# A two-block mixture-of-experts stage put into one block, with expert tiles taken from a growing queue and their first weights fetched per tile on ScalarE

**Profiler page.** The page is one execution under the profiler, slowest core; times in us unless marked ns, Lnnn a source line. Parts: engine busy times, 40 slices in busy tenths (PEclk is TensorE's granted clock), DMA queues, the critical chain, the costliest instruction groups (busy, mean ns, idle before and its releaser), DMA issues. The chain is left out here.

```text
span 4541.9 us, 47421 instructions
## 1 busy us (share of the span) xinstructions
PE 2760.5 (61%) x12379; PEld 2178.5 (48%) x12379; DVE 2106.8 (46%) x3862; ACT 1140.7 (25%) x2893; POOL 2595.1 (57%) x2731
## 2 busy tenths in 40 slices
PE   5333433433333343344558899958777777768998
PEld 4333333333333333334447644446666666656665
DVE  7322222224222222224635344458888888873444
ACT  6111111110100111112324322234444444424222
POOL 6677777776777777774520142057777777751000
PEclk9655656655555655666679999978888888876999
DMA  4422222222222122223233365344444444430000
GB/s 130 90 53 53 53 53 53 53 53 73 53 53 53 53 53 53 53 53 95 76 119 105 105 216 195 162 146 139 135 140 138 137 140 137 138 119 22 16 16 24
DMA packets 200821, 409.75 MB, mean 90 GB/s; under 512 B 51763, under 2 KB 125123, under 8 KB 193636
## 3 DMA queue, kind: packets, MB, share of 16 engines
q0 software_dynamic: 102016, 246.46, 20.1%
q1 hardware_dynamic: 84868, 153.14, 9.6%
q10 hardware_dynamic: 13664, 6.91, 0.6%
HBM read 305.56 MB, written 104.44 MB: 90 GB/s over the span
## 5 line engine op out<-in xcount | busy, mean ns | idle before, releaser
L722 POOL DMA_INDIRECT ring<-t_gcn,idx x1564 | 1476.5, 944 | 515.6 <-issue 476.0
L783 PE MATMUL psum<-ring,big 128*128 x3328 | 756.0, 420 | 1226.9 <-SPq L730 1216.3
L783 PEld LDWEIGHTS psum<-ring,big 128*128 128x128 f32 x3328 | 704.8, 323 | 1278.1 <-issue 1278.1
L1612 POOL DMA_INDIRECT xs_ring<-t_msg,idx x832 | 797.6, 959 | 380.3 <-issue 249.2
L808 DVE TENSOR_TENSOR big<-big,psum 128x1024 f32 x208 | 254.0, 1221 | 1448.0 <-PE psum L783 1447.2
L749 ACT COPY psum<-zero_sum 128x1024 f32<-128x1024 f32 x208 | 211.0, 1015 | 1761.1 <-DVE big L808 1743.1
L1745 PE MATMUL psum<-xs_ring,a_hot 128*128 128x264 f32 x1456 | 405.9, 439 | 0.0
L1745 PEld LDWEIGHTS psum<-xs_ring,a_hot 128*128 128x128 f32 x1456 | 329.4, 226 | 74.5
L1499 PE MATMUL psum<-big,a_xnt 128*128 128x512 f32 x784 | 355.1, 596 | 0.5 <-ACT a_xnt L1471 0.5
L1404 POOL DMA_INDIRECT a_back<-t_y,m_addr x98 | 97.9, 999 | 438.5 <-POOLq L1208 279.6
L220 DVE TENSOR_TENSOR big<-dloc,psum 128x1024 f32<-128x1024 f32 x208 | 252.4, 1214 | 4.3 <-PEq L702 4.3
(11 more groups left out here) (424 smaller groups left out, 4290.2 us busy)
## 6 DMA issues: line engine op xcount, KB each, us to landing
t_msg<-a_rows SPq DMA_DIRECT2D x49, 1056.0 KB, 3.9
a_near<-t_near SPq DMA_DIRECT2D x52, 512.0 KB, 4.3
ring<-t_gcn,idx POOLq DMA_INDIRECT x1564, 2.5
m_xin<-t_tok SPq DMA_DIRECT2D x105, 128.0 KB, 2.1
t_y<-m_yb SPq DMA_DIRECT2D x105, 128.0 KB, 2.0
xs_ring<-t_msg,idx POOLq DMA_INDIRECT x832
xs_ring<-in_x SPq DMA_DIRECT2D x7, 896.0 KB, 11.9
t_xs<-xs_ring SPq DMA_DIRECT2D x7, 896.0 KB, 6.4
```

What stands on the lines that cost most here:

```text
L722: g.indirect_dma_start(out=ring[:, p % HALF_RING * 8 + j, :], out_offset=None, in_=t_gcn[conv], in_offset=bass.IndirectOffsetOnAxis(ap=idx ...
L783: m = t.matmul(opened[:, bass.ds(to[j], ROW_BYTES)].bitcast(F32), hot[q % 2][:, j, :], ring_bytes[:, bass.ds(at[j], ROW_BYTES)].bitcast(F3 ...
L1612: g.indirect_dma_start(out=ring[:, slot, :, :].rearrange("p h c -> p (h c)"), out_offset=None, in_=t_msg, in_offset=bass.IndirectOffsetOnA ...
```

**Timings so far.**

- runs: 4547.61, 4541.72, 4548.05 us (median 4547.61)
- span of the profiled execution: 4541.9 us
- busy over the span: PE 2760.5 us (61%), DVE 2106.8 (46%), ACT 1140.7 (25%), POOL 2595.1 (57%)
- routing block: from 2104.9 us to 2317.9 us
- expert block: from 2317.9 us to 2587 us
- DMA: 409.75 MB, mean 90 GB/s

**Task.**

```python
edge_index = jnp.stack([src, dst])
x = x + _L0_gnn_ref(_layernorm(x), W1, b1, W2, b2, edge_index)        # two graph convolutions
x = x + _L0_ffn_ref(_layernorm(x)[None], router_w, w1, b1, w2, b2)[0] # mixture of experts
x = x + _L1_gnn_ref(...)   # graph attention
x = x + _L1_ffn_ref(...)   # second mixture

# _L0_ffn_ref, per token, 8 experts of 256 -> 256 -> 256, the best two taken
logits = tokens @ router_w.T
rw, re = top_k(softmax(logits), 2)
rw = rw / rw.sum(-1)
out = tokens
for e in range(8):
    h = gelu(tokens @ w1[e] + b1[e])       # exact gelu
    out = out + combine[:, e] * (h @ w2[e] + b2[e])
```

**Change tried.** The two blocks become one. Nodes of groups 0 to 2 are mapped, and groups 0 and 1 routed, before the loop over the slots starts; the rest of the node work, the routing of groups 2 to 6, the score pieces and the addresses stand inside that loop, at slots given by the tables `QUEUED`, `SECTION`, `ROUTED`, `LOADS`, `SCORES` and `MOVES`. `QUEUED` is [0, 7, 21, 35, 49, 63, 77, 105]: a group that is routed gives its section of the queue, tiles already full, of whichever expert; the last section takes what is left. So the order of the tiles is no longer by expert, and every address is moved in the end from the queue's order (`readdress`, three operations over 128 x 784 elements, seven times). The square root becomes integer and product steps on DVE (`moments`), the softmax becomes a difference of two logits with one Tanh at the end, and the residual is scaled on ACT by one Identity activation per node tile (`residual`) instead of an addition on DVE. Seven copies of the zero tile are written at the start.

In the experts, `w1` tiles are now the stationary operand (four matmuls of 128 moving columns per slot, in place of two of 256), so the hidden layer comes out already turned: the second pair of transposes (L1261) and its copy (L1300) go, and the bias goes into the Gelu activation (two of 128 x 128 in place of DVE's addition and one of 128 x 256). The turned tile has one PSUM buffer instead of two. `w1` is no longer held whole: a copy `t_w1` with 2 KB per partition is made in DRAM during the first convolution (two transfers on ACT's queue), and each slot's 256 KB is fetched into one of four buffers (WB), begun by ACT. Register batches are of seven slots.

```diff
 FINAL = slice(17, 33)
 LINK = P + 1
-RS = NT + 1
+RS = 64
 SLOTS = (2 * NPAD + EXPERTS * (P - 1)) // P
-S0 = RS * EXPERTS
+S0 = RS * (EXPERTS - 1) + NT + 1
...
+                                if q == HEADS:
+                                    for k in range(KD):
+                                        a.dma_start(t_w1[:, :, k, :], m_w1[:, k * P:(k + 1) * P, :]).then_inc(s_same.sem, 16)
...
-                    top1, top2, total = (sb(f"m_{k}", [P, GT], F32, ph) for k in ("top1", "top2", "total"))
-                    taken = sb("m_taken", [P, EXPERTS, GT + 1], F32, ph)
...
-                    begun = sb("m_begun", [1, SLOTS], F32, ph)
-                    s_scaled, s_turned, s_evened, s_mapped, s_summed, s_const = (
-                        sig(f"s_r_{k}") for k in ("scaled", "turned", "evened", "mapped", "summed", "const"))
...
+            XB, YB, WB, PIECE = 6, 4, 4, 512
+            STORE = XB + 4
+            PIECES = KD * TYPES * D // PIECE
+            QUEUED = [0] + [2 * GT * g - GT for g in range(1, NG)] + [SLOTS]
+            SECTION = [sum(QUEUED[s + 1] <= i for s in range(NG)) for i in range(SLOTS)]
+            LOADS = QUEUED[4] + 4
+            ROUTED = {GT + 1: 2, **{QUEUED[s] + 13: s + 2 for s in range(1, NG - 2)}}
+            ALL_CHOSEN = QUEUED[5] + 1
+            LINKS = QUEUED[4]
+            MOVES = QUEUED[6] + 2
+            SCORES = QUEUED[5] + 7
...
+                def batch(engine, regs, table, i):
+                    if i % GT == 0:
+                        engine.wait_ge(s_table.sem, s_table.base + SECTION[i] + 1)
+                        engine.load(regs, where[0:1, table, i // GT, 0:GT])
+
+                def norm_at(i):
+
+                    if i < GT:
+                        return 2 * GT + i
+                    j = i - QUEUED[SECTION[i]] - 4 if i < SLOTS else GT
+                    return (SECTION[i] + 2) * GT + j if 0 <= j < GT and SECTION[i] + 2 < NG else None
+
+                def projected_after(i):
+
+                    if i < GT:
+                        return 3 * GT + i
+                    g, j = (SECTION[i] + 3, i - QUEUED[SECTION[i]]) if i < SLOTS else (NG, 0)
+                    return g * GT + j // 2 if g < NG and j % 2 else None
+
+                def upright_after(i):
+
+                    return projected_after(i + 1)
+
...
+                        for i in range(SLOTS + STORE):
+                            if i < SLOTS:
+                                if i in QUEUED:
+                                    g = SECTION[i]
+                                    sp.wait_ge(s_sent[g % 2].sem, s_sent[g % 2].base + 32 * GT * (g // 2 + 1))
+                                    if g == NG - 1:
+                                        sp.wait_ge(s_pad.sem, s_pad.base + 16 * EXPERTS)
+                                        sp.wait_ge(s_out.sem, s_out.base + 16 * GT)
+                                batch(sp, from_of, 0, i)
+                                if i >= XB:
+                                    sp.wait_ge(s_turned.sem, s_turned.base + i - XB + 1)
+                                sp.dma_start(xin[i % XB][:], tok_tiles[sp.snap(from_of[i % GT], min_val=0, max_val=EXPERTS * RS - 1)]
+                                             ).then_inc(s_xin[i % XB].sem, 16)
+                            if i == LOADS:
+                                sp.wait_ge(s_mapped.sem, s_mapped.base + NT)
+                                for m, a in enumerate((a_src, a_dst)):
+                                    sp.dma_start(attn[:, m, :], a.rearrange("h d o -> (h d o)").unsqueeze(0).to_broadcast([P, D])).then_inc(s_in.sem, 16)
+                            if LOADS < i <= LOADS + PIECES:
+                                k, q = divmod(i - LOADS - 1, PIECES // KD)
...
+                        def fetch_w1(i):
+                            batch(a, w1_of, 1, i)
+                            if i >= WB:
+                                a.wait_ge(s_up.sem, s_up.base + i - WB + 1)
+                            a.dma_start(w1[i % WB][:], t_w1[a.snap(w1_of[i % GT], min_val=0, max_val=EXPERTS - 1)]
+                                        ).then_inc(s_w1[i % WB].sem, 16)
...
+                        def bend(i):
+                            batch(a, bias_of, 1, i)
+                            a.wait_ge(s_up.sem, s_up.base + i + 1)
+                            if i >= 3:
+                                a.wait_ge(s_down.sem, s_down.base + i - 2)
+                            e = a.snap(bias_of[i % GT], min_val=0, max_val=EXPERTS - 1)
+                            for c in range(KD):
+                                m = a.activation(ht[i % 3][:, c * P:(c + 1) * P], ps[1 + i % 2][:, c * P:(c + 1) * P], ACT.Gelu,
+                                                 bias=b1c[:, e, c:c + 1])
+                            m.then_inc(s_gelu.sem, 1)
+
+                        for n in range(2 * GT):
+                            even_node(n)
+                        for g in range(2):
+                            for n in range(g * GT, (g + 1) * GT):
+                                even_flip(n)
+                            for n in range(g * GT, (g + 1) * GT):
+                                residual(n)
+                            for n in range((g + 2) * GT, (g + 3) * GT if g == 0 else 3 * GT + 1):
...
+                        for i in range(SLOTS + 1):
+                            if i == ALL_CHOSEN:
+                                a.wait_ge(s_lead.sem, s_lead.base + NG)
+                                a.activation(lead[:], lead[:], ACT.Tanh, scale=0.5).then_inc(s_tanh.sem, 1)
+                            if i == 0:
+                                for k in range(WB - 1):
+                                    fetch_w1(k)
+                            if i < SLOTS:
+                                even(i)
+                            if i >= 1:
+                                bend(i - 1)
+                            if i + WB - 1 < SLOTS:
+                                fetch_w1(i + WB - 1)
+                            n = upright_after(i)
+                            if n is not None:
+                                even_node(n)
+                            if norm_at(i) is not None:
+                                residual(norm_at(i))
+                                even_flip(norm_at(i))
...
+                        def up(i):
+                            t.wait_ge(s_even.sem, s_even.base + i + 1)
+                            t.wait_ge(s_w1[i % WB].sem, s_w1[i % WB].base + i // WB * 16 + 16)
+                            if i >= 2:
+                                t.wait_ge(s_gelu.sem, s_gelu.base + i - 1)
...
+                        def down(i):
+                            batch(t, down_of, 1, i)
...
+                        for i in range(SLOTS + 2):
+                            if i < SLOTS:
+                                turn(i)
+                            if 1 <= i <= SLOTS:
+                                up(i - 1)
+                            if i >= 2:
+                                down(i - 2)
+                            if projected_after(i) is not None:
+                                project(projected_after(i))
+                            if upright_after(i) is not None:
+                                upright(upright_after(i))
+                            if norm_at(i) is not None:
+                                flip(norm_at(i))
+                            if i and norm_at(i - 1) is not None:
+                                logits(norm_at(i - 1))
+                            if i - 1 in ROUTED:
+                                ranks(ROUTED[i - 1])
...
+                        def moments(g):
+                            w = slice(g * GT, (g + 1) * GT)
+                            me, mo_, ve, vo = (bn6[:, w, k] for k in (1, 4, 2, 5))
+                            mean_g, tmp_g, rstd_g = mean[:, w], lntmp[:, w], rstd[:, w]
+                            settle()
...
+                            settle()
+                            v.tensor_scalar(root_i[:], rstd_g.bitcast(I32), 1, None, ALU.arith_shift_right).then_inc(c.sem, c.up())
+                            settle()
+                            v.tensor_scalar(root_i[:], root_i[:], -1.0, float(0x5F3759DF), ALU.mult, ALU.add).then_inc(c.sem, c.up())
+                            settle()
+                            root = root_i[:].bitcast(F32)
+                            for k in range(3):
+                                v.tensor_tensor(tmp_g, root, root, ALU.mult).then_inc(c.sem, c.up())
+                                settle()
+                                v.scalar_tensor_tensor(tmp_g, tmp_g, -0.5, rstd_g, ALU.mult, ALU.mult).then_inc(c.sem, c.up())
+                                settle()
+                                v.scalar_tensor_tensor(rstd_g if k == 2 else root, tmp_g, 1.5, root, ALU.add, ALU.mult).then_inc(c.sem, c.up())
+                                settle()
```

(54 more changed lines are left out.)

898 lines of the change are left out of this document (407 added, 491 removed).

**Forecast.** A latency-bound routing block (PE and DVE alternating) precedes a PE-bound expert block. Merged terms sum to 364 us at full clock, plus 20 for the clock: 384 against 482, so 4547.6 - 98 = 4450 us; range 4405 to 4500.

**Outcome.**

| | before | after |
|---|---|---|
| median (lowest to highest) | 4546.15 (4541.72 to 4548.05), 4 runs | 4446.84 (4444.83 to 4449.35), 4 runs |
| span of the profiled execution | 4541.9 | 4442.9 |
| the two blocks, now one | 2104.9 to 2587 | 2108.7 to 2488.8 |

What follows compares the result with a forecast made beforehand.

Steps and rivals of the forecast that it cites:

- The turn and the register batches: Expert slots on PE: a turn falls from 2.16 to 1.97 us; 28 batch loads become 15 on PE.
- The start: Before the slot loop: group 1's addresses at 58 us after the block's start, slot 0 ending at 65.4.
- The copy `t_w1`: Weight copy in DRAM during a convolution that POOL's issue paces: cost 0, at most 3 us.
- Slots 1 to 6, section 5, section 6 and the tail: Four stretches of the merged block, put at 25, 42.6, 65 and 6 us at full clock.
- Section 5's wait: SP waits at slot 77 for the last scatter and pads; PE stops at slot 75, 13 us of stall.
- DVE term of +6: Section 6: DVE paces six slots with score steps and wide steps, 3.4 us against 1.97, adding 6 us.
- Sections 1 to 4: Fourteen slots each: 41 us three times, 37 for section 4, 160 in sum, with DVE's work hidden.
- The clock term of 20: PE's granted clock in the loop taken as 0.88, adding 20 us to the full-clock sum (bounds 5 and 40).
- A: Rival for the merged loop: the clock holds and the waits overlap, 4420 us; chance 0.15.
- B: Rival: the ring of weight fetches paces turns at 2.8 us, about 50 us more, 4500 us; chance 0.11.
- C: Rival in sections 1 to 4: PE and DVE wait on each other in 35 node slots, 4485 us; chance 0.14.
- D: Rival: low clock, mean about 0.65 or below in the loop, slower than before, up to 4641 us; chance 0.04.

**Why the prediction was right, and where its terms were not.**

- **The turn and the register batches** held: 1.98 for 1.97, and the run with the turned experts alone took 37 us off where these terms give 39.
- **The start** held: group 1's addresses came at 2165.3, 56.6 us after the block's start (58 forecast), and slot 1 after 66.4 (65.4; up to 68.8 in the other runs), with PE's clock at 0.69. **The copy `t_w1`** stays unpriced: the block begins 3.8 us later than before, over the bound of 3, but in the runs that all have this copy it begins between 2105.1 and 2110.1, and there is one trace without it.
- **Slots 1 to 6, section 5, section 6 and the tail** held within 0.5 us each. Section 5's wait is 10 us above a turn (13 forecast), and slots of 2.7 to 4.4 us ahead of it make the rest. In section 6 the DVE term of +6 was right: moving the scores away took 5 us off.
- **Sections 1 to 4 were mis-sized.** The step that failed is "the flip of a group's first tile waits for `moments` ... against 2.2 that PE still has: 2.2". I let `moments` start on an idle DVE, and only the flip wait for it. In sections 2 and 3 it starts behind `queue` and a register batch, in sections 1 to 3 `upright` waits for it too, and in section 4 the links and a late store stand ahead as well; so the four gaps are 22 us above 2.8 a slot, not 9. Section 4, forecast as the shortest at 37 since it has no maps, became the longest at 45.2. Leaving the moments out took 14.4 us off by slot 55. The line "DVE has about 30 us per section and hides" failed the same way: a sum over a section says nothing of the order in it.
- **The clock term of 20 was right for a wrong reason.** The granted clock (0.88 over the block) is what I had taken from the neighbours, but that mean holds the start's 0.69; sections 1 to 4, for which I had said 0.85 to 0.9, had 0.96, 0.92, 0.92 and 0.89. The sections are 15 us over their terms and the start 1; of the sections' part 13 are the gaps themselves and 6.7 the slots behind them, where PE ran at the low level, against some 5 us that other slots were shorter. The missed waits and the overpriced clock stood in for each other: that the sum came this close is luck. The Trainium skill ("TensorE: Matmul & The Clock Gate", Part 1) has the throttled state as the default that activity releases, and the trace agrees: `up` is 1.92 right behind a wait and 1.06 a slot later.
- **Rivals.** A (waits overlap, the clock holds) would have needed sections without gaps. B fell with the run on two buffers and the one without fetches. C named the mechanism of the gaps, PE and DVE waiting for each other in order, but at 4 places instead of 35. D's point, a clock of 0.65, was met in no section (0.88 is the lowest).
- **Left open:** what is left of the gap at slot 54 without moments (8.9) or without links (9.6). The traces name its parts, PE behind `queue` and the batch and a store's late landing ahead of them, and the stores moved nearer took 1.8 us off it (12.0 to 10.2); a run without all of them wasn't made. Nor was one without the pads.

**What to carry to other kernels.**

When side work is woven into a paced loop, write down for the helping engine what stands ahead of each step that the pacing engine waits for; the price of a step is not its own length but that of the run of steps it closes, and the step behind the last needed result wants a slot or two of distance. Before a stall at a fixed event, look at what is queued behind the waiting instruction: moving two stores ahead of it took 4.8 us off the loop with no new work, part of it at a second such wait, which I hadn't looked for. And judge such edits by the length of the edited stretch in the trace, since the rest of the program may vary by as much as the gain: the profiled executions here took from 1954 to 1962 us behind the block, and those that share all the code ahead of it reached it anywhere from 2105.1 to 2110.1.

**What the runs showed of the hardware.**

ACT mixed Gelu, Identity, plain copies and one Tanh through the whole loop with a single table load there:

```profile
L1051 ACT ACTIVATE m_ht<-psum,m_b1c 128x128 f32<-128x128 f32 x210 | 66.2, 365 | 69.2 <-PE psum L1148 64.0 <-PE psum L1159 4.9
...
L1051 ACT ACT_TABLE_LOAD x1 | 1.3, 1283 | 1.4 <-PE psum L1148 1.4
```

A Gelu of 128 x 128 with a bias is 365 ns. A register batch of seven on DVE held it up for 0.9 to 1.8 us (7.0 us in five batches between 2200 and 2400), where the batches of eight in the earlier trace rows had 1.2 on PE. And with the weight fetches left out (37.8 MB moved between 2200 and 2480 in place of 62.9) the median landings of token loads and stores were 0.8 and 1.4 us shorter, without moving the time by anything that can be measured.
